# A causal mask in a fused gated cross-attention layer: from step 12 written into PSUM by VectorE instead of accumulated by TensorE, with two small VectorE operations placed later in the step

## What was changed

From step 12 on, the two mask matmuls are left out. VectorE copies a full 128 x 128 f32 mask, repeated for four heads, into the scores' bank once the exponentials of the step before have read it, right behind `ot_lo` (and, at j = 2, behind the normalized `xn`); TensorE waits for that copy and accumulates onto it. The full mask is prepared once: GpSimd clears it, VectorE copies two 64 x 64 blocks into it ahead of the steps. In all steps the rest of the tokens (`xt_lo`, j = 0) and the own keys' variances (`k_var`, j = 2) are moved from ahead of `row_max` and `exp_bias` to behind them.

```diff
--- before.py
+++ after.py
@@ -72,6 +72,9 @@
 WARM_MATMULS, WARM_COLS = 11, 384
 
 
+MASK_ON_VECTOR_FROM = 12
+
+
 def native(kind, i, t):
 
     return t < NATIVE_TILES[kind][i]
@@ -110,6 +113,7 @@
         const = sb("const", [P, C_ALL])
         mask = sb("mask", [P, LEN], bf16)
         ident_bf = sb("ident_bf", [P, P], bf16)
+        mask_all = sb("mask_all", [P, P])
         ident = const[:, C_ID:C_ID + P]
         minus_half = sb("minus_half", [P, HPG])
 
@@ -207,6 +211,7 @@
         out_done = sem("out_done")
 
         half_set = sem("half_set")
+        mask_cleared, mask_filled, mask_set = sem("mask_cleared"), sem("mask_filled"), sem("mask_set")
         tables_ready = sem("tables_ready")
         gates_ready = sem("gates_ready")
         scales_ready = sem("scales_ready")
@@ -683,7 +688,9 @@
                     if isinstance(u, int) and step(u, k) == 0:
                         pe.wait_ge(tables_ready, 6)
                     scores = four(ps_s)
-                    for r in range(2):
+                    if step(u, k) >= MASK_ON_VECTOR_FROM:
+                        pe.wait_ge(mask_set, step(u, k) - MASK_ON_VECTOR_FROM + 1)
+                    for r in range(2 if step(u, k) < MASK_ON_VECTOR_FROM else 0):
                         rows = slice(r * LEN, (r + 1) * LEN)
                         nc.tensor.matmul(scores[rows, :, rows], ident_bf[:, rows],
                                          mask[:, :].unsqueeze(1).broadcast_to([P, HPG, LEN]),
@@ -1044,6 +1051,21 @@
                     col = C_COS if n % 2 == 0 else C_SIN
                     nc.vector.tensor_tensor(rope[:, n, :], const[:, col:col + DIM], rope[:, n, :], ALU.mult)\
                         .then_inc(tables_ready, 1)
+            def fill_mask():
+
+                dve.wait_ge(mask_cleared, 1)
+                for r in range(2):
+                    rows = slice(r * LEN, (r + 1) * LEN)
+                    last = nc.vector.tensor_copy(mask_all[rows, rows], const[rows, C_MASK:C_MASK + LEN])
+                last.then_inc(mask_filled, 1)
+
+            def set_mask(s):
+
+                if s == MASK_ON_VECTOR_FROM:
+                    dve.wait_ge(mask_filled, 1)
+                dve.wait_ge(exp_ready, s)
+                nc.vector.tensor_copy(four(ps_s), mask_all[:, :].unsqueeze(1).broadcast_to([P, HPG, P])).then_inc(mask_set, 1)
+
             def scales():
                 dve.wait_ge(small_in, 16)
                 nc.vector.tensor_scalar(tanh_scale[:, :], small[:, S_GATE:S_GATE + FC], 0.5 / FF_IN_SCALE, None, ALU.mult)\
@@ -1148,6 +1170,10 @@
                                             ALU.subtract, ALU.mult).then_inc(x2_ready, 1)
 
 
+                if is_step(u, k) and step(u, k) >= MASK_ON_VECTOR_FROM:
+                    set_mask(step(u, k))
+
+
                 if j == 3 and is_tile(u, m + 2):
                     dve.wait_ge(ln_inv_ready, tile(u, m + 2) + 1)
 
@@ -1196,18 +1222,6 @@
                                             ALU.subtract).then_inc(x2_lo_ready, 1)
 
 
-                if j == 0 and is_tile(u, m + 1) and tile(u, m + 1) >= TOKENS_SPLIT_FROM:
-                    dve.wait_ge(xt_hi_ready, tokens_split(tile(u, m + 1)))
-                    nc.vector.tensor_tensor(xt[1][:, nxt, 0:KC, :].rearrange("p c n -> p (c n)"), ps_t[:, 0:HID],
-                                            as_f32(xt[0][:, nxt, 0:KC, :].rearrange("p c n -> p (c n)")), ALU.subtract)\
-                        .then_inc(xt_lo_ready, 1)
-
-                if j == 2 and is_tile(u, m + 1):
-                    dve.wait_ge(ks_squared, tile(u, m + 1) + 1)
-                    dve.wait_ge(kc_inv_ready, tile(u, m + 1) + 1)
-                    nc.vector.tensor_scalar(k_var[:, :], k_ssq[:, :], 1.0 / DIM, RMS_EPS, ALU.mult, ALU.add)\
-                        .then_inc(ks_var_ready, 1)
-
                 if at_step(u, k) in SHORT_OF_VECTOR:
                     attention_low(u, k)
 
@@ -1220,6 +1234,18 @@
                     nc.vector.scalar_tensor_tensor(exp_bias[:, :], row_max[:, :], -1.0, q_scale[:, k % 2, :],
                                                    ALU.mult, ALU.mult).then_inc(bias_ready, 1)
 
+
+                if j == 0 and is_tile(u, m + 1) and tile(u, m + 1) >= TOKENS_SPLIT_FROM:
+                    dve.wait_ge(xt_hi_ready, tokens_split(tile(u, m + 1)))
+                    nc.vector.tensor_tensor(xt[1][:, nxt, 0:KC, :].rearrange("p c n -> p (c n)"), ps_t[:, 0:HID],
+                                            as_f32(xt[0][:, nxt, 0:KC, :].rearrange("p c n -> p (c n)")), ALU.subtract)\
+                        .then_inc(xt_lo_ready, 1)
+
+                if j == 2 and is_tile(u, m + 1):
+                    dve.wait_ge(ks_squared, tile(u, m + 1) + 1)
+                    dve.wait_ge(kc_inv_ready, tile(u, m + 1) + 1)
+                    nc.vector.tensor_scalar(k_var[:, :], k_ssq[:, :], 1.0 / DIM, RMS_EPS, ALU.mult, ALU.add)\
+                        .then_inc(ks_var_ready, 1)
 
                 if j == 2 and is_tile(u, m + 2):
                     ln_count = tile(u, m + 2) + 1
@@ -1337,6 +1363,7 @@
             dve.wait_ge(q_squared, 1)
             nc.vector.tensor_scalar(ssq_eps[:, :], ssq[:, :], DIM * RMS_EPS, None, ALU.add).then_inc(ssq_moved, 1)
             scales()
+            fill_mask()
             run_steps(dve, one_step)
 
 
@@ -1458,6 +1485,7 @@
 
             nc.gpsimd.memset(ones_bf[:, :], 1.0).then_inc(ones_set, 1)
             nc.gpsimd.memset(minus_half[:, :], -0.5).then_inc(half_set, 1)
+            nc.gpsimd.memset(mask_all[:, :], 0.0).then_inc(mask_cleared, 1)
             first_roots()
             run_steps(pool, one_step)
```

More of the change, by code:

```diff
@@ L1196, in one_step @@
                                             ALU.subtract).then_inc(x2_lo_ready, 1)
+                if at_step(u, k) in SHORT_OF_VECTOR:
+                    attention_low(u, k)
+                if is_step(u, k):
+                    dve.wait_ge(scores_made, step(u, k) + 1)
+                    nc.vector.tensor_reduce(row_max[:, :], four(ps_s), AX.X, ALU.max).then_inc(max_ready, 1)
+                    dve.wait_ge(max_ready, step(u, k) + 1)
+                    dve.wait_ge(q_scale_ready, step(u, k) + 1)
+                    nc.vector.scalar_tensor_tensor(exp_bias[:, :], row_max[:, :], -1.0, q_scale[:, k % 2, :],
+                                                   ALU.mult, ALU.mult).then_inc(bias_ready, 1)
                 if j == 0 and is_tile(u, m + 1) and tile(u, m + 1) >= TOKENS_SPLIT_FROM:
@@ L1209, in one_step @@
                         .then_inc(ks_var_ready, 1)
-                if at_step(u, k) in SHORT_OF_VECTOR:
-                    attention_low(u, k)
-                if is_step(u, k):
-                    dve.wait_ge(scores_made, step(u, k) + 1)
-                    nc.vector.tensor_reduce(row_max[:, :], four(ps_s), AX.X, ALU.max).then_inc(max_ready, 1)
-                    dve.wait_ge(max_ready, step(u, k) + 1)
-                    dve.wait_ge(q_scale_ready, step(u, k) + 1)
-                    nc.vector.scalar_tensor_tensor(exp_bias[:, :], row_max[:, :], -1.0, q_scale[:, k % 2, :],
-                                                   ALU.mult, ALU.mult).then_inc(bias_ready, 1)
                 if j == 2 and is_tile(u, m + 2):
```

## What the kernel has to compute

```python
x = x + tanh(g_xattn) * attention(layernorm(x), ctx, wq, wk, wv, wo, wk_ctx, wv_ctx, q_norm_w, k_norm_w)
x = x + tanh(g_ffn) * feed_forward(layernorm(x), gate_w, up_w, down_w, scales)
# x and ctx: (16 batches, 64 tokens, 256). attention: 16 heads of 128, 4 groups of keys and values.
#   q, k, v = projections; q, k: RMS norm and rotary embedding; k_ctx, v_ctx: from ctx (keys only RMS norm)
#   k_full = [k_ctx, k], v_full = [v_ctx, v]                       # 64 context keys, 64 own keys
#   scores = q @ k_full.T / sqrt(128) + mask                       # mask: -inf where an own key is later than the query
#   out = softmax(scores) @ v_full @ wo
# feed_forward: weights rounded to e4m3, silu(x @ gate) * (x @ up) @ down, each with its scales; width 768
```

## Baseline

| | before |
|---|---|
| time, median of 3 runs | 312.34 us (312.22 to 312.68) |
| profiled execution, its own time | 312.29 us |
| its span | 310.2 us |
| TensorE (PE) busy | 294.8 us (95%) |
| VectorE (DVE) busy | 229.4 us (74%) |
| ScalarE (ACT) busy | 232.2 us (75%) |
| GpSimd (POOL) busy | 180.8 us (58%) |
| busy in the stretch 30 to 60 us | PE 28.95, DVE 27.96, ACT 22.93, POOL 19.77 |
| busy in the stretch 150 to 180 us | PE 30.00, DVE 21.66, ACT 24.42, POOL 18.29 |
| busy in the stretch 270 to 290 us | PE 17.59, DVE 13.89, ACT 14.46, POOL 11.12 |
| granted TensorE clock | 1.00 in every stretch |
| chain that ended last, by engine | PE 31%, ACT 27%, DVE 25%, issue 8%, POOL 6% |

### Its profile

The page is one execution under the profiler, slowest core; times in us unless marked ns, Lnnn a source line. Parts: engine busy times, 40 slices in busy tenths (PEclk is TensorE's granted clock), DMA queues, the critical chain, the costliest instruction groups (busy, mean ns, idle before and its releaser), DMA issues.

```text
span 310.2 us, 6558 instructions
## 1 busy us (share of the span) xinstructions
PE 294.8 (95%) x2231; PEld 234.8 (76%) x2231; DVE 229.4 (74%) x481; ACT 232.2 (75%) x893; POOL 180.8 (58%) x177
## 2 busy tenths in 40 slices
PE   6896989998999999999999999999999999988876
PEld 3354656675877888888888888888888888877765
DVE  1668998889888898769875787758775976676553
ACT  2468687887789978888977768787887778776632
POOL 1225695567747687457955586457755685556330
PEclk9999999999999999999999999999999999999999
DMA  6999000000000010000000010000000000000001
GB/s 200 389 389 394 15 17 2 0 1 2 18 3 0 1 36 2 0 0 21 19 0 2 0 37 0 2 1 20 0 3 0 2 17 4 2 0 19 0 0 36
DMA packets 6720, 12.84 MB, mean 41 GB/s; under 512 B 800, under 2 KB 4256, under 8 KB 6688
## 3 DMA queue, kind: packets, MB, share of 16 engines
q1 hardware_dynamic: 6688, 12.43, 11.3%
HBM read 11.38 MB, written 1.05 MB: 40 GB/s over the span
## 4 chain that ended last, share of the span: by engine, by line
PE 31%; ACT 27%; DVE 25%; issue 8%; POOL 6%; DMA 2%; SPq 1%; DVEq 0%; POOLq 0%
ACT probs L932 10%; ACT squares L768 6%; PE ps_y L444 5%; DVE row_max L1217 4%; DVE exp_bias L1220 3%; DVE q_sin L1082 3%; PE ps_attn L737 3%; PE ps_transposed L430 3%; ACT qt L852 3%; PE ps_scores L693 3%; DVE q_rot L1078 2%; PE ps_kv L418 2%; ACT const L825 2%; PE ps_probs L430 2%; DMA const<-in_constants_dram 2%
## 5 line engine op out<-in xcount | busy, mean ns | idle before, releaser
L932 ACT ACTIVATE probs<-ps_scores,exp_bias,q_scale 128x128 f32<-128x128 f32 x128 | 57.0, 456 | 26.5 <-DVE exp_bias L1220 26.4
L1395 POOL TENSOR_TENSOR q_rot<-q_rot,q_sin 128x512 f32<-128x512 f32 x31 | 39.7, 1281 | 17.6 <-DVE q_sin L1082 17.5
L1439 POOL TENSOR_TENSOR probs<-probs,row_inv 128x512 f32<-128x512 f32 x32 | 36.3, 1134 | 19.0 <-DVE row_inv L1273 19.0
L1346 POOL TENSOR_TENSOR q_scale<-ssq_eps,minus_half 128x4 f32<-128x4 f32 x32 | 38.8, 1213 | 10.5 <-DVE ssq_eps L1243 9.8
L1357 POOL TENSOR_TENSOR fuse_lo<-fuse,fuse_hi 128x256 fp32r<-128x256 f32 x21 | 15.4, 733 | 41.8 <-ACT fuse_hi L777 41.8
L768 ACT ACTIVATE squares<-ps_q 128x128 bf16<-128x128 f32 x128 | 34.1, 292 | 5.9 <-PE ps_q L412 4.1
L737 PE MATMUL ps_attn<-pt,values 128*128 128x256 f32 x128 | 33.4, 383 | 0.0
L693 PE MATMUL ps_scores<-kt,qt 128*64 128x128 f32 x512 | 33.3, 273 | 0.0
L1078 DVE TENSOR_TENSOR q_rot<-ps_q,rope 128x512 f32<-128x512 f32 x31 | 21.2, 684 | 11.9 <-ACT squares L768 11.9
L693 PEld LDWEIGHTS ps_scores<-kt,qt 128*64 128x64 f32 x512 | 28.9, 137 | 0.0
L908 ACT ACTIVATE pt<-ps_probs 128x512 f32<-128x512 f32 x32 | 19.2, 600 | 11.8 <-PE ps_probs L430 11.6
(11 more groups left out here) (190 smaller groups left out, 832.0 us busy)
## 6 DMA issues: line engine op xcount, KB each, us to landing
q_raw<-in_wq_dram SPq DMA_DIRECT2D x4, 512.0 KB, 8.7
o_raw<-in_wo_dram SPq DMA_DIRECT2D x4, 512.0 KB, 11.6
ctx_t<-in_ctx_dram SPq DMA_DIRECT2D x8, 128.0 KB, 2.6
out_dram<-x_sb SPq DMA_DIRECT2D x8, 128.0 KB, 1.9
stage<-in_gate_w_dram SPq DMA_DIRECT2D x2, 384.0 KB, 10.4
stage<-in_up_w_dram SPq DMA_DIRECT2D x2, 384.0 KB, 11.4
x_sb<-in_x_dram SPq DMA_DIRECT2D x1, 768.0 KB, 13.4
stage<-in_down_w_dram SPq DMA_DIRECT2D x2, 384.0 KB, 13.1
```

The costliest lines, as they stand in the source:

```text
L932: last = nc.scalar.activation(probs[:, i, :], ps_s[:, i * P:(i + 1) * P], ACT.Exp, bias=exp_bias[:, i:i + 1], scale=q_scale[:, k % 2, i:i ...
L1346: return nc.gpsimd.tensor_tensor(dst, src, minus_half[:, 0:src.shape[1]], ALU.pow)
L1395: nc.gpsimd.tensor_tensor(q_rot[:, :, :], q_rot[:, :, :], q_sin[:, :, :], ALU.add)\
L1439: nc.gpsimd.tensor_tensor(probs[:, :, :], probs[:, :, :], row_inv[:, :].unsqueeze(2).broadcast_to([P, 4, P]), ALU.mult).then_inc(probs_rea ...
```

## Measured

Change in run time: +0.62%.

The kernel became slower: 314.43 us (median of 4 runs, 314.15 to 314.57) against 312.28 us (median of 4 runs, 312.14 to 312.68), a ratio of 1.0062 with a 95% interval of 1.0044 to 1.0079. That is 1.9 us more by the ratio, 2.15 us by the medians and 2.0 us by the spans (312.2 against 310.2 us). The forecast was 311.0 us, between 308.6 and 313.2.

The account below looks back on a forecast made before the run. The prediction took TensorE to bound steps 12 to 27, with VectorE and ScalarE keeping step. It summed 2.2 us gained, 0.8 lost in the last four steps and 0.1 at the start to 1.3 us gained: 311.0 us, between 308.6 and 313.2.

Parts of the forecast that it names:

- Step 1: Steps 12 to about 27: TensorE, busy 30.00 of 30 us, sets the pace; VectorE and ScalarE's loop is hardly shorter.
- Step 2: TensorE, scores: removing two mask matmuls saves 0.14 us per step, 2.2 us over 16 steps up to step 27.
- Step 3: VectorE at j = 2: no idle gap for the 0.6 to 0.7 us copy, but moving the variances frees 0.81 us.
- Step 4: VectorE at j = 0: moving the tokens' rest off the way to the bias frees some 0.35 of 0.41 us.
- Step 5: Last four steps: each copy holds up the scores by about 0.4 us; half of 1.6 us shows, 0.8 us lost.
- Two smaller steps: VectorE: most copy time falls into idle gaps of 0.88 and 0.76 us; two small start copies cost up to 0.2.
- The rival named in the prediction: Later variances delay GpSimd's chain to ln_inv: 0.5 us lost in each of seven tiles, copies unhidden, 314 us; slower: chance 0.25.

## Afterwards

### Why the prediction was wrong

**What made the kernel slower.** Two groups of the twenty copies of the mask. The four at j = 2 of steps 12 to 27 cost 2.3 us: with the mask matmuls back on TensorE in those steps, both kernels with copies up to step 27 only, the span went from 311.5 to 309.2 us. The four in steps 28 to 31 cost 0.9 us: with the mask matmuls back in them the loss fell from 2.0 to 1.1 us. Against these 3.2 us stand 0.7 us from the new order (310.4 to 309.7 us by itself) and 0.5 us from TensorE's lighter steps at j = 0, 1 and 3 (309.7 to 309.2). The sum is 2.0 us, as measured.

The traces give nearly the same without the start of the kernel: 2.3 - 0.8 - 0.4 + 0.9 is 2.0 us, and the change adds 0.86 and 0.98 us, 1.84 together (us between the starts of `row_max`):

| kernel | step 13 to 27 | 27 to 31 | median span, before on the same chip |
|---|---|---|---|
| before | 121.12 | 28.88 | |
| the change | 121.98 | 29.86 | 312.2, 310.2 |
| new order alone | 120.28 | 29.09 | 309.7, 310.4 |
| new order, no mask from step 12 | 119.79 | 28.91 | 309.05, 310.4 |
| copies up to step 27 | 122.16 | 29.00 | 311.5, 310.4 |
| the same without those at j = 2 | 119.84 | 29.00 | 309.2, 310.4 |
| that with an unused copy behind the rotations at j = 2 | 120.50 | 29.02 | 309.75, 310.2 |
| the change with the old order | 123.46 | 29.74 | 313.5, 310.2 |

The second and the fifth line have the same program up to step 27 and differ by 0.18 us, so the terms here are sure to some 0.2 us.

**Step 1, nearly right: TensorE sets the pace from step 12 to 27, and VectorE and ScalarE run in a loop that is hardly shorter.** It is the other way round by a little in the kernel before: there the chain of waits between 150 and 190 us runs through VectorE, ScalarE and GpSimd, although TensorE is shown busy for 30.00 of 30 us from 150 to 180. At the end of step 18 it is:

```profile
182.89 0.81 DVE k_var L1208
183.70 0.60 DVE row_max L1217
184.31 0.02 issue
184.33 0.17 DVE exp_bias L1220
```

Only with the new order does the chain run from matmul to matmul through steps 18 and 19. A busy share of 100% did not tell which of two nearly equal loops sets the pace. The Trainium skill says in "Perfetto Trace Analysis", section "Identifying the Most-Contended Engine", that TensorE's matmul busy share is not a good measure of how close a kernel is to roofline, because matmuls are pipelined; this trace agrees so far as the 30.00 of 30 us said nothing of which loop set the pace.

**Step 2, wrong in size: two mask matmuls are worth 0.14 us, 2.2 us up to step 27.** The distance from the first mask matmul to the first product behind it is 0.14 us. But the kernel with the new order and no mask at all takes 1.02 us from the first product to the transposes behind the scores, where the kernel with the mask has 1.10 us from its first mask matmul: 0.08 us. And the kernel's time gained less than that: leaving out all twenty pairs brought 0.65 us (309.7 to 309.05), leaving out the twelve at j = 0, 1 and 3 brought 0.5 us. So this term came to a quarter of its size. The spacing at the front of a group of matmuls overstates what leaving it out brings; the length of the whole group is a closer bound, but a bound.

**Step 3, wrong and the main failure: at j = 2 the copy is paid for by the variances that leave the way to the bias.** The copy was put at nothing here, and its four cost 2.3 us. Both terms have about the right size on the branch to the exponentials: the copy starts everything behind it 0.60 us later, and `k_var` with its 0.81 us goes away from ahead of `row_max`. In the traces of before and after, `k_sin` starts at 180.39 and 181.33, 0.94 us later, and `row_max` at 183.62 and 183.83, only 0.21 us later; 0.34 us of either had been brought along from earlier steps, so the branch to the exponentials even gained 0.13. But there is a second branch, which starts between the two: ScalarE squares the own keys once `k_sin` is made, and TensorE's next projection overwrites their bank only when the squares are done. Nothing was taken away on that branch. The timelines of ScalarE, before and then after, show the wait grow by the length of the copy:

```profile
181.10 0.28 ACT L768 ACTIVATE squares<-ps_kv 128x128 bf16<-128x128 f32 x1 [0.55 <-DVE k_sin L1179]
```

```profile
182.04 0.28 ACT L775 ACTIVATE squares<-ps_kv 128x128 bf16<-128x128 f32 x1 [1.15 <-DVE k_sin L1205]
...
186.83 0.60 ACT L852 ACTIVATE ot_hi<-ps_attn 128x512 fp32r<-128x512 f32 x1 [0.21 <-PE ps_attn L744]
```

TensorE then stood idle for 0.41 us, its projection started 0.92 us later than before (182.41 to 183.33), the attention 0.91 us later (184.80 to 185.71), and `ot_hi`, the rounded attention outputs, 0.54 us (186.29 to 186.83), with the same 0.34 us in it. The 0.20 us left of it is what this tile adds. A copy of the same form placed behind both rotations, where that branch has left already, cost 0.19 us instead of 0.58.

**Step 4, wrong: at j = 0 the tokens' rest gives some 0.35 us.** `row_max` does start earlier by that much, but the bias does not end earlier. In the kernel after, the timelines of VectorE and of GpSimd around step 16:

```profile
166.59 0.75 DVE L1234 SCALAR_TENSOR_TENSOR exp_bias<-row_max,q_scale 128x4 f32<-128x4 f32 x1
```

```profile
166.04 1.28 POOL L1422 TENSOR_TENSOR q_rot<-q_rot,q_sin 128x512 f32<-128x512 f32 x1 [0.29 <-DVE q_sin L1104]
```

The bias, 0.16 us where nothing is in its way, ends at 167.34, 0.02 us behind GpSimd's addition at 167.32. Before, it started at 166.58 and took 0.42 us, again up to GpSimd's end (166.97). Both are 0.34 us later, as the step before: the gain at j = 0 went into this wait. At j = 2 the same shadow made the new order a gain: `row_max`, which reads PSUM, runs during GpSimd's addition, while `k_var` in its place took 0.80 us and held `row_max` back until the addition's end.

**Step 5, right: in the last four steps the copy holds up the scores.** The prediction put 0.8 us on it, half of four times 0.4 us and without a reason for the half, and 0.9 us were measured; that the sizes meet is in part luck. There the output projection stands behind the scores, so TensorE has none of it to do while it waits for them; it waited three times for the copy, 3.5 us in all, the longest 1.7, where before it had waited 1.6 us for the turned queries. Two smaller steps were right as well: the twelve copies at j = 0, 1 and 3 fell into idle time of VectorE and cost nothing that shows, and the two small copies at the start, put at 0.1 us, cost about that (`row_max` of step 9 starts 0.12 us later).

**The rival named in the prediction** (the later variances hold up GpSimd's chain to `ln_inv`, 314 us) has the measured time nearly right, by luck and not by its cause: the order alone made the kernel 0.7 us faster, and with the copies in place it saves 1.3 us. Nor do its terms lead to 314 us: seven times 0.5 us are 3.5 us, which with 311.0 us makes 314.5 and with 312.3 us 315.8. That chain did come into force in one kernel, with the unused copy behind the rotations.

**Open.** By the length of the group of matmuls twenty pairs should be worth 1.6 us, and 0.65 us were measured; where the rest went is not shown. The order saves 0.7 us alone and 1.3 us beside the copies. The traces place both gains mainly between steps 13 and 27 (121.12 to 120.28, and 123.46 to 121.98 us). The cause of the loss in steps 28 to 31 rests on the waits and on one kernel without those four copies, not on each copy by itself.

### What to carry to other kernels

Work moved onto an engine with idle time must be placed by the branches that leave that engine behind it, not by its sum of busy time: twelve copies of 0.6 us were free and let TensorE save 0.5 us, and four, ahead of an operation on whose result ScalarE and then TensorE waited, cost 2.3 us. An operation taken away further down does not pay for one put in further up if a branch leaves between the two. Price what is removed from a pipelined engine by the length of the whole group with and without it, not by the spacing of its first instructions, and take even that as the most it can bring: here the spacing said 0.14 us, the group 0.08, the time 0.03 to 0.04.

### What the runs showed of the hardware that was not expected

VectorE's small operations on SBUF do not finish while GpSimd's 128 x 512 addition runs. In steps 8 to 29 of the kernel after `exp_bias` took 0.73 to 0.77 us at j = 0, 1 and 3 and ended each time 0.01 to 0.03 us behind GpSimd; at j = 2, where the addition was nearly over when it came, it took 0.16 to 0.17 us. `k_var` took 0.80 us in its shadow and 0.17 us out of it. `row_max`, whose source is in PSUM, took 0.68 us either way. The Trainium skill says in "SBUF — State Buffer", section "Summary: rules for kernel authors": with VectorE in a two-port mode, or reading two inputs from SBUF while GpSimd reads SBUF, the one that issues second is blocked until the first is done. The trace agrees for `exp_bias`, which has two inputs in SBUF and starts behind the addition. So part of the 0.73 to 0.80 us of these small operations is a wait for GpSimd, and letting `exp_bias` start earlier, as at j = 0, made it longer and its end no earlier.
